# A post-norm decoder layer on one core: the second head's key split goes to ScalarE and GpSimd, and the norms' steps are placed anew

### What is the reference?

```python
def reference(x, ctx, W_Q, W_K, W_V, W_O, Wq, Wk, gamma_raw, gate_weight, gate_up_proj, down_proj, similarity):
    x = layernorm(x + attn(x, W_Q, W_K, W_V, W_O))
    x = layernorm(x + xattn(ctx, x, Wq, Wk, gamma_raw))
    return layernorm(x + ffn(x, gate_weight, gate_up_proj, down_proj, similarity))

def attn(x, W_Q, W_K, W_V, W_O):
    q, k, v = (einsum('bsd,hed->bhse', x, W) for W in (W_Q, W_K, W_V))
    scores = where(causal, -1e9, einsum('bhse,bhme->bhsm', q, k) * scale)
    return einsum('bhse,hde->bsd', einsum('bhsm,bhme->bhse', softmax(scores), v), W_O)

def xattn(h, adj_raw, Wq, Wk, gamma_raw):          # h = ctx, adj_raw = x
    sim = ...                                      # (h Wq)(h Wk), mean over 4 heads
    A = sigmoid(sim) * (sim >= 76th largest of its row)
    A = (A + transpose(A)) * 0.5
    return (1 - gamma) * adj_raw + gamma * A

def ffn(x, ...):
    combine = ...                                  # top 8 of 32, the lower 4 rerouted by similarity
    y = sum over experts of (silu(x wg.T) * (x wu.T)) @ wd.T * combine[:, expert]
```

### Which lines change?

The lo part of the second head's keys (`k1`) is no longer made by VectorE from the PSUM bank. ScalarE copies the bank raw into `v_raw[1]`, makes hi from that copy at the start of the next group of four slots, and GpSimd subtracts. The bank is free after the raw copy. Two mixes of the norms move to the next slot, four top-k steps change slots, and in blocks 3 and 4 GpSimd waits for a step of VectorE (`shift_done[0]`, `normed_dve`) before it makes lo of the next expert weights.

```diff
-TOPK_OF_SLOT.update({35: 0, 36: 3, 42: 1, 43: 1, 45: 1, 46: 1})
+TOPK_OF_SLOT.update({35: 0, 36: 3, 42: 0, 43: 0, 45: 2, 46: 2})
...
-    (41, "end"): [("mix", 0)],
+    (42, "early"): [("mix", 0)],
     (42, "mid"): [("symmetric", 2)],
-    (42, "end"): [("mix", 1), ("stats", 1, 0)],
+    (42, "end"): [("stats", 1, 0)],
+    (43, "early"): [("mix", 1)],
...
         def qk_count(f):
-            return 4 * f[0] + FILLS.index(f[1]) + 1
+            return 3 * f[0] + FILLS.index(f[1]) + 1
...
             if name == "fill":
                 pair_n, what = i
+                if what == "k1":
+                    return k1_raw_done, pair_n + 1
...
+            def k1_rest(pair_n):
+                pool.wait_ge(k1_hi_done, pair_n + 1)
+                hi, lo = fill_views((pair_n, "k1"))
+                minus_hi(lo, v_raw[1][:], hi).then_inc(k1_lo_done, 1)
...
             for n in range(ITEMS):
                 if n:
                     normalise(n)
+                if n % 4 == 0:
+                    k1_rest(n // 4)
...
                 if n in (3, 4):
                     run(POOL_AFTER[n])
+                    pool.wait_ge(*((shift_done[0], HALVES) if n == 3 else (normed_dve, HALVES)))
                 if n in SPLIT_BLOCK:
                     ffn_lo(SPLIT_BLOCK[n])
...
+            def k1_copy(pair_n):
+                act.wait_ge(filled, FILL_AT[pair_n, "k1"] + 1)
+                wait(act, v_lo_done, 2 * pair_n)
+                act.activation(v_raw[1][:], bank_of(("fill", (pair_n, "k1"))), ACT.Copy).then_inc(k1_raw_done, 1)
+
+            def k1_top(pair_n):
+                act.wait_ge(k1_raw_done, pair_n + 1)
+                wait(act, scored, 4 * pair_n)
+                act.activation(fill_views((pair_n, "k1"))[0], v_raw[1][:], ACT.Copy).then_inc(k1_hi_done, 1)
...
             def v_copy(pair_n, j):
...
+                if j == 1:
+                    act.wait_ge(k1_lo_done, pair_n + 1)
...
-            fill_hi(HEAD_FILLS[3])
+            k1_copy(0)
...
                 if n % 2 == 0 and n >= 4:
                     exponent(n)
+                if n % 4 == 0:
+                    k1_top(n // 4)
...
                 elif second:
-                    fill_hi(second)
+                    k1_copy(second[0])
...
                 mask_and_min(n)
-                if n % 4 == 0:
-                    late = (n // 4, "k1")
-                    fill_rest(late)
...
             def score(n):
                 pair_n, a, j = item(n)
-                pe.wait_ge(qk_lo_done, 4 * pair_n + 2 * a + 2)
+                pe.wait_ge(qk_lo_done, 3 * pair_n + a + 2)
+                if a:
+                    pe.wait_ge(k1_lo_done, pair_n + 1)
```

More of the change, by code:

```diff
@@ L322, in program @@
         filled, qk_hi_done, qk_lo_done, v_hi_done, v_lo_done = sem_each("filled qk_hi_done qk_lo_done v_hi_done v_lo_done")
-        (v_raw_done,) = sem_each("v_raw_done")
+        v_raw_done, k1_raw_done, k1_hi_done, k1_lo_done = sem_each("v_raw_done k1_raw_done k1_hi_done k1_lo_done")
         scored, low_masked, masked, exp_done, inv_done, norm_done, turned = sem_each("scored low_masked masked exp_done inv_done norm_done turned")
```

### What did one profiled run look like?

How to read it: one execution, slowest core, us unless ns; L and a number is a source line. 1 busy time by engine, 2 the same in 40 slices (tenths; PEclk the granted TensorE clock), 3 DMA queues, 4 the chain that set the end, 5 groups by cost and what they waited for, 6 DMA issues and landing times. The chain is left out here.

```text
span 522.2 us, 10379 instructions
## 1 busy us (share of the span) xinstructions
PE 508.5 (97%) x3372; PEld 457.9 (88%) x3372; DVE 359.6 (69%) x1025; ACT 308.1 (59%) x746; POOL 340.7 (65%) x396
## 2 busy tenths in 40 slices
PE   8999999999999999999999999799999999999995
PEld 6899999999999999899988988688888888888894
DVE  2679878889888888888896548765534444444466
ACT  5887778778777776786767554554223333322234
POOL 5866767778667887766769554788826464633224
PEclk9999999999999999999999999999999999999999
DMA  7731121233212221221210152342054333112012
GB/s 204 238 127 52 41 82 52 52 91 102 86 58 63 72 62 35 69 62 50 63 32 11 40 188 78 112 134 84 9 167 129 101 113 120 63 61 62 30 52 83
DMA packets 27382, 43.47 MB, mean 83 GB/s; under 512 B 4160, under 2 KB 11968, under 8 KB 27328
## 3 DMA queue, kind: packets, MB, share of 16 engines
q1 hardware_dynamic: 27328, 42.79, 26.5%
HBM read 41.60 MB, written 1.18 MB: 82 GB/s over the span
## 5 line engine op out<-in xcount | busy, mean ns | idle before, releaser
L729 POOL TENSOR_TENSOR silu_c<-silu_g,cw 128x512 f32<-128x512 f32 (+1 forms) x52 | 63.5, 1221 | 87.0 <-ACT silu_g L924 49.3
L971 DVE TENSOR_TENSOR h_lo<-h_sb,h_hi 128x512 fp32r<-128x512 f32 (+1 forms) x52 | 58.7, 1128 | 72.0 <-ACT h_hi L932 71.9
L595 POOL TENSOR_SCALAR probs_n<-probs,inv_sum,zero 128x128 f32<-128x128 f32 (+1 forms) x128 | 63.8, 508 | 54.3 <-DVE inv_sum L1010 52.8
L804 ACT ACTIVATE probs<-s_neg,row_min 128x128 f32<-128x128 f32 (+1 forms) x128 | 57.0, 447 | 45.9 <-DVE row_min L1004 45.9
L971 DVE TENSOR_TENSOR qk<-bank_f,qk 128x512 fp32r<-128x512 f32 x64 | 44.2, 690 | 13.5 <-ACT qk L773 13.4
L773 ACT ACTIVATE qk<-bank_f 128x512 fp32r<-128x512 f32 x64 | 37.5, 586 | 19.8 <-PE bank_f L1270 19.7
L579 POOL TENSOR_TENSOR wf_lo<-wf_raw,wf_hi 128x768 fp32r<-128x768 f32 x24 | 48.8, 2033 | 0.3 <-ACT wf_hi L826 0.3
L924 ACT ACTIVATE silu_g<-bank_s 128x512 f32<-128x512 f32 (+1 forms) x26 | 14.7, 564 | 52.8 <-PE bank_s L1270 52.7
L924 ACT ACTIVATE silu_g<-bank_f 128x512 f32<-128x512 f32 (+1 forms) x26 | 14.6, 563 | 49.0 <-PE bank_f L1270 49.0
L579 POOL TENSOR_TENSOR v_lo<-v_raw,v_hi 128x512 fp32r<-128x512 f32 x32 | 42.7, 1334 | 1.0 <-ACT v_hi L785 1.0
L932 ACT ACTIVATE h_hi<-h_sb 128x512 fp32r<-128x512 f32 (+1 forms) x52 | 30.8, 593 | 15.5 <-DVE h_sb L1221 15.5
(11 more groups left out here) (239 smaller groups left out, 1877.5 us busy)
## 6 DMA issues: line engine op xcount, KB each, us to landing
wf_raw<-w_ffn SPq DMA_DIRECT2D x24, 384.0 KB, 3.8
cw<-combine_dram SPq DMA_DIRECT2D x29, 192.0 KB, 2.8
raw_b<-w_qk SPq DMA_DIRECT2D x16, 256.0 KB, 2.8
raw_v<-w_v SPq DMA_DIRECT2D x16, 256.0 KB, 2.6
raw_o<-w_o SPq DMA_DIRECT2D x32, 128.0 KB, 2.2
raw_a<-w_qk SPq DMA_DIRECT2D x15, 256.0 KB, 2.6
cw<-combine_dram SPq DMA_DIRECT2D x30, 128.0 KB, 2.8
cw<-combine_dram SPq DMA_DIRECT2D x33, 64.0 KB, 2.7
```

The source lines that it names most:

```text
L595: pool.tensor_scalar(dst[:, part], probs[:, part], inv_sum[:, j:j + 1], zero[:, 0:1], ALU.mult, ALU.add).then_inc(norm_done, 1)
L729: pool.tensor_tensor(silu_c[n % 2][:, part], silu_g[n % 2][:, part], cw[n % CW_BUFS][:, part], ALU.mult).then_inc(silu_c_done, 1)
L804: act.activation(probs[:, part], s_neg[:, part], ACT.Exp, bias=row_min[:, j:j + 1], scale=-1.0, accum_out=row_sum[:, j:j + 1]).then_inc(ex ...
L971: return dve.tensor_tensor(dst, src, hi.bitcast(F32), ALU.subtract)
```

### How long did it take before?

| | before |
|---|---|
| time, median of 3 runs (us) | 524.33 (523.59 to 525.03) |
| the profiled execution: its own time / its span (us) | 524.01 / 522.2 |
| TensorE (PE) busy | 508.5 us, 97% |
| VectorE (DVE) busy | 359.6 us, 69% |
| GpSimd (POOL) busy | 340.7 us, 65% |
| ScalarE (ACT) busy | 308.1 us, 59% |
| mean granted clock of TensorE | 0.998 |

### What was expected?

TensorE was taken to bound the attention, so only its idle places could gain: 2.5 us at the norms plus 0.5 us at 200 to 220 us, 3.0 us in all, from 524.3 to 521.3 us (range 519.7 to 523.6 us).

### What happened to the run time?

The edit hardly moved the run time (-0.33%).

| | before | after |
|---|---|---|
| time, median of 8 runs (us) | 524.88 (523.59 to 525.34) | 523.08 (522.62 to 523.43) |
| the profiled execution: its own time / its span (us) | 524.01 / 522.2 | 523.43 / 521.6 |
| VectorE / GpSimd / ScalarE busy (us) | 359.6 / 340.7 / 308.1 | 349.3 / 361.2 / 316.9 |

The ratio is 0.9967, with a 95% interval of 0.9957 to 0.9978: the kernel became 1.8 us faster, where 3.0 us had been forecast. VectorE lost 10.3 us of work; GpSimd took on 20.5 us, where 21.3 us had been counted.

What follows compares the result with a forecast made beforehand.

Steps and rivals of the forecast that it cites:

- the norms of the second half: Passage to the expert layer, 320 to 340 us: GpSimd waiting for each shift was credited 2.5 of a 2.82 us wait.
- the crowded slots around 210 us: Attention, 200 to 220 us: TensorE misses 0.64 us while mixes and top-k steps crowd VectorE; 0.5 us credited.
- most slots should absorb: Attention: sixteen added GpSimd subtractions of 1.33 us, 21.3 us in all, were expected to fit in most slots.
- The mechanism: Before the second norm: VectorE's shift apparently held until GpSimd's weight split ends, 1.79 us against 0.16 us elsewhere.
- The rival that was named: Six attention slots splitting expert weights: GpSimd late, TensorE waits about 1 us each, norm gain lost; 530 us; slower given 0.06.
- Taking the subtractions off VectorE shortens nothing by itself: Attention, 20 to 200 us: TensorE is busy 179.97 of 180.00 us, so removing VectorE's key subtractions alone gains nothing.

### Why was the prediction right in its direction and wrong in its size?

The forecast was 3.0 us faster, as 2.5 us at the norms of the second half plus 0.5 us in the crowded slots around 210 us, with nothing taken off for the keys. Measured: 1.8 us faster, 523.08 us (ratio 0.9967, 0.9957 to 0.9978). Taken apart by further runs, the two waits gave 3.6 us, the moved mixes and top-k steps another 0.65 us, and the key split took 2.7 us back: 1.6 us together, beside the 1.8 us measured. That the time still fell into the stated range, 519.7 to 523.6 us, is in part luck: the gains came out 1.3 us above their credit (4.3 us against 3.0 us) and so covered half of a cost that had been put at nothing.

**The step that failed: "most slots should absorb" GpSimd's sixteen extra subtractions.** This is the main cause of the outcome: the key split, priced at nothing, costs 2.7 us. With all else of the change kept and the split taken out the kernel took 520.35 us instead of 523.08 us (the kernel before took 524.64 us beside the one and 524.88 us beside the other). With the split alone the kernel took 529.27 us against 524.72 us. Thirteen subtractions were indeed absorbed. The other three met steps of the routing and a step of the second layer norm, and slots 46, 53 and 58 lost 0.95, 1.02 and 1.26 us. Undoing the split for these three pairs of heads alone gave 519.81 us and the old length of all three slots. The forecast had weighed GpSimd's total (137 of 180 us busy) and not what stands beside each subtraction.

**The mechanism was in the forecast, and was applied to one side only.** I had read that a four-column shift on VectorE takes 1.79 us beside a GpSimd subtraction and 0.16 us elsewhere, and counted the gain of parting them. The change also puts a new GpSimd subtraction of 1.3 us beside other steps of VectorE whose operands lie in SBUF, and in two of the three slots they were delayed in the same way: before slot 53's wait a comparison of 128x512 took 1.70 us instead of 0.86 us, before slot 46's a norm of two tiles 1.93 us instead of 0.93 us. For instructions with two SBUF inputs the Trainium skill says so on its page "SBUF — State Buffer", section "Who interferes with whom": a VectorE instruction with two SBUF inputs contends with a GpSimd instruction that reads SBUF. The traces agree with it for the shift (1.79 us against 0.16 us) and the comparison (1.70 us against 0.86 us). The norm reads one tile and columns of scalars, which that sentence does not cover; its delay is what the trace shows.

**The rival that was named pointed at the wrong slots.** The strongest way to a slower time had GpSimd falling behind in the six slots that also split expert weights, at 1 us each. Those six slots take the same before and after, to 0.01 us. GpSimd did fall behind once, among the slots of the routing, and that is the third of the three delays: in slot 58 its normalising, queued behind the key subtraction, a weight split and five small routing steps, began 2.58 us after the slot's start instead of 1.33 us, and TensorE waited 1.42 us.

**The norms: right mechanism, sized too small.** Credited 2.5 us. GpSimd's two waits alone brought the kernel from 524.64 to 521.0 us, 3.6 us. Three things stand behind that. Both shifts fell to 0.16 us and the blocks up to the eighth came 3.3 us earlier, and 1.0 to 1.3 us of it was given back. The split that now waits makes GpSimd run without a pause from 329.9 to 342.2 us, its products come 0.3 us earlier where ScalarE's inputs to them come 1.2 us earlier, and TensorE waits 0.63 us for the routing of the second half. That this postponed split is what gives the gain back was read from the trace and not tested. And in a second trace of the kernel before, TensorE's clock fell to 0.50 around the end of the 2.8 us wait, which cost 1.4 us more; by the mean clocks of the timed executions most are like this one, and the trace that the forecast was read from happened to be one without the fall.

**The crowded slots: right place, size not settled.** Credited 0.5 us from the idle time of one stretch. Slot 44 fell from 5.60 to 4.39 us, and it did so too with the keys left on VectorE (4.38 us), but not with the split alone (5.63 us): the 1.2 us in this slot come from the moved mixes and top-k steps. By time they seem to be worth less: with the two waits in both, adding the moved steps took the kernel from 521.0 to 520.35 us, 0.65 us, near the credit; no run has the moved steps alone. The moved steps also soften the split's worst slot: without them slot 46 took 8.57 us, with them 5.82 us.

**"Taking the subtractions off VectorE shortens nothing by itself": right.** With the split alone no slot gained from it but slot 57, by 0.3 us.

### What carries over to other kernels?

Before work moves to GpSimd, list what VectorE does in the same moment, and what stands behind the new work in GpSimd's own order: where VectorE's operands lie in SBUF, price the pair as one after the other, slot by slot, and do not divide a total over all slots. Here that price is an upper bound: the comparison lost 0.84 us to a subtraction that still had 1.15 us to run. A trace that shows a tiny operation taking as long as its neighbour's large one is a reason to look at every such pair in the kernel, those that the change creates included. And a part of a change that gains (here two waits, 3.6 us) is worth timing without the part it came with.

### What did the runs show that I had not expected?

A wait of TensorE can cost more than its length: behind 2.8 us of idle time the granted clock was 0.50 (1.2 GHz) for the next 2 us and 0.71 on average in the 2 us after that in one execution, and stayed at 1.00 (2.4 GHz) in another of the same kernel. With the key split alone it fell to 0.50 behind a wait of only 1.85 us; TensorE had been busy 2.15 us of the 4 us around that wait.

Which of VectorE and GpSimd is held seems to follow from which starts first: the comparison was held when it started 0.14 us behind a GpSimd subtraction, and in the kernel before, where it started 0.33 us ahead of one, it was the subtraction that took 1.67 us instead of about 1.3 us. The two also seem to take turns at the boundaries of instructions: the comparison that was held by one GpSimd subtraction (252.70 to 253.99 us) ran before the next one, which then took 1.75 us instead of 1.29 us.
